# The w1 product of the sorting stage: two 64-column halves instead of two zero-padded 128-column weights

### What does this kernel compute?

```python
xn = layernorm(x)
q = l2_normalize(heads(rms_norm(xn @ qkv_w[0:256].T, q_norm_w)))   # 4 heads of 64
# one chunk of 512 tokens: only the first weights of the scan act on the output
gq = silu(einsum('bhd,bcd->bhc', W0, q))        # hidden 128 per head
hq = einsum('bhd,bcd->bhc', W2, q)
o  = einsum('boh,bhc->bco', W1, gq * hq)        # 64 per head: the product that is changed
s  = softmax(xn @ centroids.T + expert_biases)  # 16 experts, the top 2 are kept
shared = (einsum('bsd,eod->bso', xn, Ws) + sum(bs)) / 2
# layer 0: x + o + (xn + routed + shared); then layer 1: attention and a ternary product
```

### What does the change do?

`w1` is 64 columns wide for each head, and the product of head j is written to partitions 64j to 64j+63 of `psB` alone. The zero fill of `w1` on GpSimd goes, and ScalarE scales the raw weights with one instruction instead of four.

```diff
-        w1 = sb("w1", [P, FH, P])
+        w1 = sb("w1", [P, FH, FD])
...
-        POOL_CONST = 4 + 3 + 1 + 2 + 3 + 4
+        POOL_CONST = 4 + 3 + 1 + 2 + 3 + 4 - 1
...
-            const(g.memset(w1[:], 0.0))
...
-                a.wait_ge(const_pool, POOL_CONST)
-                for h in range(FH):
-                    o = h % 2 * FD
-                    a.activation(w1[:, h, o:o + FD], raw_1[:, h], ACT.Copy, scale=0.5).then_inc(w1_act, 1)
+                a.activation(w1[:], raw_1[:], ACT.Copy, scale=0.5).then_inc(w1_act, 1)
...
-                        pe.wait_ge(w1_act, FH)
+                        pe.wait_ge(w1_act, 1)
...
-                        pe.matmul(psB[:, 0], wshare[:, k, rows_m], tokens, start=(k == 0), stop=False)
+                        pe.matmul(psB[:, 0], wshare[:, k, rows_m], tokens, start=(k == 0), stop=False, skip_group_check=True)
...
-                        mm = pe.matmul(psB[:, 0], w1[:, 2 * m + j], th[:, first:first + 3:2, j], start=False, stop=(j == 1))
+                        mm = pe.matmul(psB[j * FD:(j + 1) * FD, 0], w1[:, 2 * m + j], th[:, first:first + 3:2, j], start=False, stop=True,
+                                       skip_group_check=True)
```

### What did one profiled run look like?

The page is one execution under the profiler, slowest core; times in us unless marked ns, Lnnn a source line. Parts: engine busy times, 40 slices in busy tenths (PEclk is TensorE's granted clock), DMA queues, the critical chain, the costliest instruction groups (busy, mean ns, idle before and its releaser), DMA issues.

```text
span 3077.0 us, 46364 instructions
## 1 busy us (share of the span) xinstructions
PE 2815.2 (91%) x13026; PEld 2038.8 (66%) x13026; DVE 2054.1 (67%) x3489; ACT 1833.8 (60%) x2635; POOL 2000.9 (65%) x1246
## 2 busy tenths in 40 slices
PE   6999688655489999999999999999999999999997
PEld 4555366444356777777777777777777777777775
DVE  6887322388866676767676666667676667766763
ACT  4555112122257777777676767777777777777774
POOL 4777500277437777777777767777777777777775
PEclk8999899865589999999999999999999999999998
DMA  4432355588622232222222222232322222232321
GB/s 136 137 123 91 127 183 185 186 268 250 213 67 65 44 80 47 74 53 67 69 52 72 53 66 61 59 77 45 76 50 70 57 64 63 58 76 44 79 47 47
DMA packets 271650, 282.97 MB, mean 92 GB/s; under 512 B 97344, under 2 KB 214336, under 8 KB 271424
## 3 DMA queue, kind: packets, MB, share of 16 engines
q1 hardware_dynamic: 259264, 248.25, 30.2%
q0 software_dynamic: 12288, 33.57, 3.5%
HBM read 131.76 MB, written 82.31 MB: 70 GB/s over the span
## 4 chain that ended last, share of the span: by engine, by line
PE 68%; ACT 1%; DVE 1%; DMA 1%; POOL 1%; issue 1%; SPq 0%; POOLq 0%; ACTq 0%; DVEq 0%
PE psV_b L1532 7%; PE psV_b L1527 7%; PE psV_b L1528 7%; PE psS_b L1515 7%; PE psS_b L1514 7%; PE psN_b L1500 7%; PE psY_b L1455 4%; PE psX_b L1455 4%; PE psY_b L1456 4%; PE psY_b L1457 4%; PE psX_b L1456 4%; PE psX_b L1457 4%; POOL pp_lo_b L1245 1%; DMA xT_lo<-xT_lo_dram 1%; PE psN_b L1584 0%
## 5 line engine op out<-in xcount | busy, mean ns | idle before, releaser
L1245 POOL TENSOR_TENSOR pp_lo_b<-pf_b,pp_hi_b 128x1024 fp32r<-128x1024 f32 x512 | 1228.6, 2400 | 609.2 <-ACT pp_hi_b L1287 523.5
L1391 DVE TENSOR_REDUCE negmax_b<-psN_b 128x2 fp32r<-128x1024 f32 x512 | 626.7, 1224 | 379.2 <-PE psN_b L1500 371.5
L1282 ACT ACTIVATE pf_b<-psS_b 128x1024 f32<-128x1024 f32 x512 | 525.7, 1027 | 239.9 <-PE psS_b L1515 236.8
L1514 PE MATMUL psS_b<-qA_b,kA_b 128*128 128x512 f32 x1024 | 405.8, 396 | 6.6 <-DVE qB_b L1406 4.8
L1515 PE MATMUL psS_b<-qB_b,kB_b 68*128 68x512 f32 x1024 | 406.3, 397 | 0.0
L1528 PE MATMUL psV_b<-pp_hi_b,vals_lo_b 128*64 128x512 f32 x1024 | 403.5, 394 | 0.0
L1527 PE MATMUL psV_b<-pp_hi_b,vals_hi_b 128*65 128x512 f32 x1024 | 402.1, 393 | 1.4
L1500 PE MATMUL psN_b<-kA_b,qA_b 128*128 128x512 f32 x1024 | 322.6, 396 | 4.6 <-DVE negmax_b L1391 4.5
L1306 ACT ACTIVATE kA_b<-psX_b 64x512 fp32r<-64x512 f32 x256 | 151.7, 593 | 290.3 <-PE psX_b L1457 285.5
L1532 PE MATMUL psV_b<-pp_lo_b,vals_hi_b 128*65 128x512 f32 x1024 | 320.1, 394 | 5.0 <-POOL pp_lo_b L1245 5.0
L1287 ACT ACTIVATE pp_hi_b<-pf_b 128x1024 fp32r<-128x1024 f32 x256 | 271.5, 1060 | 8.1
(11 more groups left out here) (201 smaller groups left out, 5394.5 us busy)
## 6 DMA issues: line engine op xcount, KB each, us to landing
kA_b<-kA_b SPq DMA_DIRECT2D x128, 256.0 KB, 3.0
qB_b<-qA_b SPq DMA_DIRECT2D x128, 256.0 KB, 2.9
inverse_b<-inverse_dram SPq DMA_DIRECT2D x256, 128.0 KB, 3.0
xs_e<-rows_dram SPq DMA_DIRECT2D x144, 128.0 KB, 2.0
results_dram<-ys_e SPq DMA_DIRECT2D x72, 256.0 KB, 2.3
x_a<-x_dram SPq DMA_DIRECT2D x16, 512.0 KB, 4.8
part_dram<-acc_a SPq DMA_DIRECT2D x32, 256.0 KB, 2.1
acc_s<-part_dram SPq DMA_DIRECT2D x32, 256.0 KB
```

The source lines that it names most:

```text
L1245: pool.tensor_tensor(pp[1][:, c], pf[:, c], pp[0][:, c].bitcast(F32), ALU.subtract).then_inc(pl_pool, 1)
L1282: a.activation(pf[:, c], psS[:], ACT.Exp).then_inc(exp_act, 1)
L1391: v.tensor_reduce(negmax[:, n.slot(2), 2 * c:2 * c + 2], psN[:], AX.X, ALU.max, negate=True).then_inc(mx_dve, 1)
L1514: pe.matmul(psS[:, t], kA[:, s, keys], qA[:, s], start=True, stop=False)
```

### How long did it take before?

| what | value |
|---|---|
| median of the runs | 3075.06 us |
| the profiled execution | 3078.73 us, span 3077.0 us |
| TensorE, VectorE, ScalarE, GpSimd busy, whole span | 91%, 67%, 60%, 65% |
| the same from 180 to 240 us (sorting) | 56.81, 49.18, 33.68, 42.58 of 60 us |
| granted TensorE clock from 60 to 320 us | 1.00 |
| four records of the `w1` products in each step | mean 595 ns, 128*128 weights over 512 columns |

### What happened to the run time?

About level: a run takes 0.23% less time than it did.

The kernel with the two halves takes 3070.46 us (median of 20 runs, 3066.58 to 3075.88). The kernel before, run beside it, takes 3077.89 us (20 runs, 3073.83 to 3082.97). The ratio is 0.9977, with an interval of 0.9970 to 0.9984: 7.1 us less (4.9 to 9.2). The profiled execution of after took 3070.34 us, its span 3068.6 us.

What follows compares the result with a forecast made beforehand. The prediction took sorting's pace to pass from TensorE in even steps to VectorE up to the mask. Saving 0.75 us times 16 gave 12 us, plus a few tenths at most from the start: 3064 us, range 3058 to 3073 us.

Steps and rivals of the forecast that it cites:

- two column halves overlap: Even step's psB on TensorE: four w1 records run as two overlapping pairs, 1.05 us instead of 1.81 us, 0.75 us saved.
- only two of the four records overlap: Case for psB's w1 records: only the middle two overlap, saving 0.3 to 0.4 us per step, 6 us in all.
- only the even step pays: Time saved in the even step's psB reaches the mask; the odd step's only lengthens TensorE's wait; 16 of 32 steps pay.
- the saving of 0.75 us fits into VectorE's 1.03 us of waiting for the tanh: Even step: VectorE waits 1.03 us for the hidden product's tanh, slack enough for the whole 0.75 us saved per step.
- almost without a gap: VectorE's stretch from the tanh at 206.62 to the mask: claimed to be work with almost no waiting.
- multiplied 0.75 us by 16 pairs of steps: Sum over sorting: 0.75 us saved in each of 16 paying steps gives 12 us; the shorter start adds a few tenths at most.

### Why was the prediction right about the direction, and its gain too high by more than half?

The prediction was 3064 us, 11 us below the 3075.06 us of the kernel before; measured were 7.1 us less (4.9 to 9.2). The main cause of the 7.1 us: the two `w1` products of a step write different halves of the sum's partitions and run at the same time, 1.01 us instead of 1.81 us for their four records, and in the steady part each two steps become 0.38 us shorter (19.00 instead of 19.38 us from mask to mask). With the same 64-column weights but both products in the same half, the records took 1.86 us again and the kernel was no faster (ratio 1.0009, 1.0000 to 1.0019).

**That two column halves overlap: right.** The prediction took it from the hidden products, which already ran two records at once in halves of the rows, and said 1.05 us; it is 1.01 us. The Trainium skill, page "TensorE: Matmul & The Clock Gate", section "Part 3: Packing small matmuls — row/col tiling", states that small products at different tile positions of the array, by rows or by columns, run concurrently; the trace agrees, with 1.81 / 1.01 = 1.8 times for two. The prediction also had a case in which only two of the four records overlap, worth 6 us. That the measured 7.1 us lie close to it is chance: all four records run in pairs, and the gain is lost elsewhere.

**That only the even step pays: right.** With the halves on even steps alone, masks were 19.00 us apart, as with the halves on every step, and the time was 0.9976 of before; on odd steps alone they were 19.39 us apart except in two pairs at a lower granted clock, and the time was 1.0001 of before. What the odd step saves becomes waiting for the mask.

**That the saving of 0.75 us fits into VectorE's 1.03 us of waiting for the tanh: wrong.** This is the term that was mis-sized: of 0.71 us saved on TensorE in each even step, 0.38 us arrived. VectorE's wait ended with ScalarE's tanh, and the tanh waited for two things that came at the same time in the kernel before: TensorE's product (205.87) and ScalarE's exponential of the scores (205.88), which itself waits for VectorE. When the product came 0.71 us earlier, the exponential did not, since it hangs on VectorE's own work (its scores come 9.82 us behind its mask in both profiles). From VectorE's last operation on the scores to its first on the tanh it was 1.26 us before (205.36 to 206.62) and 1.10 us after (201.72 to 202.82): 0.16 us of the 1.03 us was usable. The other 0.22 us came behind it, where VectorE's work up to the mask takes 8.08 us from the tanh on instead of 8.30: the prediction called this stretch almost without a gap, but in the kernel before VectorE paused there for ScalarE's squares of `psR`, whose product TensorE makes behind `psB` (squares until 209.17, VectorE's product from 209.21; after, until 204.82 and from 205.19). Moving ScalarE's exponential behind the tanh brought the masks to 18.68 us apart in the undisturbed pairs, 0.32 us more; the same move in the kernel before, where the tanh's input came no earlier, left 19.38 us.

**The sum.** The prediction multiplied 0.75 us by 16 pairs of steps. In the two profiles 5.1 us come from the steady part (from the second mask to the fifteenth, 251.92 us before and 246.85 us after). The last products of the stage end at 355.7 us before and 347.6 us after, 8.1 us earlier. Of the 3 us between, 1.2 lie ahead of the second mask and 1.8 behind the fifteenth. They are not taken apart. In the five kernels with the old start (zero fill and four scalings) the second mask already lies anywhere from 58.70 to 60.13 us, and in the last steps the granted clock differs between the two profiles (0.71 from 325 to 330 us before, 1.00 from 315 to 320 us after, at about the same step). First masks lie at 37.1 to 38.2 us in these five and at 36.9 to 37.4 us in three with the shorter start (one scaling, no zero fill), so that start is worth under 1 us.

### What carries over to other kernels?

The length of a wait is not the slack behind it. Before a saving is counted, look at what the releaser itself waited for, on its own engine too: an instruction ahead of it in the queue may end at the same moment and become the new limit. Here two products of 64 columns that write different halves of the output's partitions run side by side (1.01 us); filled up with zeros to 128 columns they run one after the other (1.81 us). And a saving in a step that the loop does not run through only becomes idle time of the engine, as with halves on odd steps alone (19.39 us between masks against 19.38).

### What was not expected of the hardware?

Shortening TensorE's work may cost its clock. Where it waited 1.12 us for the mask in each two steps, the granted clock fell to about a half behind the wait in some pairs, 1.7 us each: in four of 13 pairs with ScalarE's exponential moved behind the tanh and halves on every step (20.36 instead of 18.68 us), in two of 13 with halves on odd steps alone (21.08 instead of 19.39 us), in none of 13 in the profile of the change itself, although it waits 1.12 us too. Where the wait was 0.58 to 0.77 us (the kernel before and halves on even steps alone, each with and without the moved exponential, and both products in the same half) no such pair of five profiles had it. With halves on every step the moved exponential gave a ratio of 0.9987, with halves on even steps alone 0.9962 (0.9948 to 0.9975), though both have 18.68 us in the undisturbed pairs: here the kernel in which TensorE has 0.8 us more work in the odd step is the faster one. That the wait brings the fall about is inferred from these pairs, in one profile of each kernel; what else decides which pair it hits stays open. In the two kernels with falls TensorE also stood 0.28 us ahead of the last hidden product before the mask (1.36 us from the start of the `w1` products to it); in the kernel after it is 1.17 us. In the stage's last steps, where TensorE waits 2.30 us ahead of a hidden product, the clock fell in the kernel before too (at about 324 us), and in the kernel after it did not (at 317 us).

A change between 128 and 64 columns came with about 0.09 us ahead of the products and 0.05 us behind them: with both products in the same half, the `wshare` products took 1.89 us instead of 1.80 from start to start and the `w1` products 1.86 instead of 1.81, and masks lay 0.16 us further apart.
